# Edge sort of a GNN + MoE kernel: histogram from two digits, ranks masked in PSUM, 15 scatters per chunk, fill issued early

### Which function is being tuned?

```python
def reference(x, src, dst, edge_weight, ...):            # 12500 nodes x 256, 200000 edges
    h = layernorm(x) @ gnn_weight
    x = x + segment_sum(edge_weight[:, None] * h[dst], src, 12500) + gnn_b
    xn = layernorm(layernorm(x)) * gamma + beta
    top_vals, top_idx = top_k(xn @ Wr + br, 2)           # 8 experts
    w_full = scatter(softmax(top_vals), top_idx)
    for e in range(8):
        y = y + (gelu(xn @ W1[e] + b1[e]) @ W2[e] + b2[e]) * w_full[:, e, None]
    return x + y
```

### What was edited?

The count takes each edge's bin as two digits (13 highs, 8 lows). VectorE writes one-hots of both for a quarter of the edges at a time, laid out by the edge's place in a group of 8, and a matmul of the two gives all pairs; VectorE masks the pairs of the same place and sums, and 8 transposes put the table in the shape it had. The casts go to ScalarE. In the sort, the triangular matrix carries 8192 on its diagonal, so that an edge's own bin stands 8192 higher in PSUM; ScalarE evicts with a Relu and a bias of -8192, and the two products on VectorE go. A further matmul with the identity per group, together with a changed second matrix, restores the sum. The digits of the position are chosen so that one scatter takes 128 runs in a row, and 15 instead of 16 scatters hold a chunk. The zero fill and the load of the first nodes no longer stand behind the address tables, and the first chunk is ranked while these are made.

```diff
+HIGHS = -(-BINS // CHAINS)
+QCH = NCH // QUARTERS
+QOCT = QCOLS // CHAINS
...
+SCATS = -(-(CHUNK * P + BINS * (RUN - 1)) // (P * RUN))
+assert SCATS <= 2 * RPH
+MASK = 8192.0
+assert HI * LO <= MASK
...
-            sp.wait_ge(s_zero, 2)
+            sp.wait_ge(s_zero, 1)
             fill_grid = runs_out.rearrange("(p t) w -> p (t w)", p=P)
             for k in range(FILLS):
                 sp.dma_start(fill_grid[:, k * FILLW:(k + 1) * FILLW], fill).then_inc(s_fill, 16)
             sp.dma_start(h_rows[0:1, :], fill[0:1, 0:D]).then_inc(s_fill, 16)
-            sp.dma_start(expert_in[ZERO_AT:ZERO_AT + EROWS, :].rearrange("(p t) d -> p (t d)", p=P),
-                         empty[:, :, :].rearrange("p t d -> p (t d)")).then_inc(s_zeroed, 16)
...
-            sp.wait_ge(s_tables, 1)
             sp.wait_ge(s_cast, 6)
             load_nodes(0)
+            sp.wait_ge(s_zero, 2)
+            sp.dma_start(expert_in[ZERO_AT:ZERO_AT + EROWS, :].rearrange("(p t) d -> p (t d)", p=P),
+                         empty[:, :, :].rearrange("p t d -> p (t d)")).then_inc(s_zeroed, 16)
+            sp.wait_ge(s_tables, 1)
...
+            g.iota(steps_hi[:, :], [[P * RPH * RUN, 2], [RUN, P]], base=0, channel_multiplier=0,
                    allow_small_or_imprecise_dtypes=True).then_inc(s_numbers, 1)
-            g.iota(run_no[:, :, :], [[P * RPH, 2], [1, RPH]], base=0, channel_multiplier=RPH,
+            g.iota(ramp_run, [[P, RPH], [P * RPH, 2], [1, P]], base=0, channel_multiplier=0,
...
-                    held(pool, "pool", s_rec, done(REC, "addr", 2 * i + b))
-                    held(pool, "pool", s_rec_row, 2 * i + b + 1)
-                    for h in range(2):
-                        for r in range(RPH):
-                            pool.indirect_dma_start(
-                                out=runs_out[:, :],
-                                out_offset=bass.IndirectOffsetOnAxis(ap=addr[:, b, h * RPH + r:h * RPH + r + 1], axis=0),
-                                in_=rec_out[:, b, h, r].rearrange("p w c -> p (w c)"), in_offset=None,
-                                bounds_check=NRUN - 1, oob_is_err=False).then_inc(s_scat[b], 16)
+                    held(pool, "pool", s_rec, done(REC, "w", 2 * i + b))
+                    held(pool, "pool", s_rec_row, 2 * (2 * i + b) + 2)
+                    for r in range(SCATS):
+                        pool.indirect_dma_start(
+                            out=runs_out[:, :],
+                            out_offset=bass.IndirectOffsetOnAxis(ap=addr[:, b, r:r + 1], axis=0),
+                            in_=rec_out[:, b, r // RPH, r % RPH].rearrange("p w c -> p (w c)"), in_offset=None,
...
+            for q in range(QUARTERS):
+                pe.wait_ge(s_quarter, q + 1)
+                for jj in range(QCH):
+                    j = q * QCH + jj
+                    at = j % 8 * LC
+                    for g in range(CHUNK // CHAINS):
+                        o = jj * (CHUNK // CHAINS) + g
+                        last = mm(bank[j // 8][0:HC, at:at + LC], highs[:, q % 2, o].rearrange("p h c -> p (h c)"),
+                                  lows[:, q % 2, o].rearrange("p l c -> p (l c)"),
+                                  start=g == 0, stop=g == CHUNK // CHAINS - 1, skip_group_check=True)
+                last.then_inc(s_hist, 1)
+            pe.wait_ge(s_diag, 2)
+            for l in range(CHAINS):
+                last = nc.tensor.transpose(bank[4 + l // 4][0:CROWS, l % 4 * HC:(l % 4 + 1) * HC], by_digit[:, l, :],
+                                           ident[0:HC, 0:HC])
+            last.then_inc(s_turned, 1)
...
-            for j in range(NCH):
-                pe.wait_ge(s_hot, j + 1)
-                for g in range(GRPS):
-                    last = mm(counts(g % 2), seen[:, P - 1 - j:2 * P - 1 - j], hist_hot[j % 2][:, g],
-                              start=j == 0 and g < 2, stop=j == NCH - 1 and g >= GRPS - 2, skip_group_check=True)
-                last.then_inc(s_hist, 1)
...
+            pe.wait_ge(s_base, 1)
+            def start_chunk(n):
+                held(pe, "pe", s_hot, n + 1)
+                held(pe, "pe", s_row_of, n + 1)
+                for b in range(2):
+                    for w in range(2):
+                        mm(counts(b), pick_row[0:CROWS, :], base16[:, w, b], start=w == 0, stop=False, skip_group_check=True)
+            def rank(g):
+                mm(counts(g % 2), tri_m[:, :], hot[:, g], start=False, stop=False, skip_group_check=True).then_inc(s_rank, 1)
+            def count(n, g):
+                pe.wait_ge(s_evac, GRPS * n + g + 1)
+                mm(counts(g % 2), rest_m[:, :], hot[:, g], start=False, stop=False, skip_group_check=True)
+                mm(counts(g % 2), ident_b[:, :], hot[:, g], start=False, stop=False, skip_group_check=True)
+            def count_rank(n, g):
+                count(n, g)
+                rank(g + 2)
...
+            start_chunk(0)
+            rank(0)
+            rank(1)
+            for g in range(GRPS - 2):
+                count_rank(0, g)
...
-                a.copy(place[:, g], counts(g % 2)).then_inc(s_evac, 1)
+                a.activation(place[:, g], counts(g % 2), ACT.Relu, bias=mask[:, 0:1]).then_inc(s_evac, 1)
...
+                a.copy(addr[:, b, :], addr_all[:, bass.ds(j, 1), :].rearrange("p a r -> p (a r)")).then_inc(s_rec_row, 1)
...
+            for q in range(QUARTERS):
+                cols = slice(q * QCOLS, (q + 1) * QCOLS)
+                act.wait_ge(s_bins, 3 * q + 3)
+                for to, of in ((high16, high_i), (low16, low_i), (bins16, tmp_sb)):
+                    a.copy(to[:, cols], of[:, cols]).then_inc(s_digits, 1)
...
             def bins_of(q):
                 cols = slice(q * QCOLS, (q + 1) * QCOLS)
                 dve.wait_ge(s_src[q], 32 if q == QUARTERS - 1 else 16)
-                link(v.tensor_scalar(tmp_sb[:, cols], src_sb[:, cols], 7, None, ALU.arith_shift_right))
-                link(v.tensor_copy(bins16[:, cols], tmp_sb[:, cols]))
...
+                v.tensor_scalar(high_i[:, cols], src_sb[:, cols], 10, None, ALU.arith_shift_right).then_inc(s_bins, 1)
+                v.tensor_scalar(low_i[:, cols], src_sb[:, cols], 7, CHAINS - 1, ALU.arith_shift_right,
+                                ALU.bitwise_and).then_inc(s_bins, 1)
+                v.tensor_scalar(tmp_sb[:, cols], src_sb[:, cols], 7, None, ALU.arith_shift_right).then_inc(s_bins, 1)
+            def digit_hots(q):
+                cols = slice(q * QCOLS, (q + 1) * QCOLS)
+                dve.wait_ge(s_digits, 3 * q + 2)
+                if q >= 2:
+                    dve.wait_ge(s_hist, q - 1)
+                for to, of, n in ((highs, high16, HIGHS), (lows, low16, CHAINS)):
+                    wide = [P, QOCT, n, CHAINS]
+                    last = v.tensor_tensor(to[:, q % 2], numbers8[:, 0:n, :].unsqueeze(1).broadcast_to(wide),
+                                           of[:, cols].rearrange("p (g c) -> p g c", c=CHAINS).unsqueeze(2).broadcast_to(wide),
+                                           ALU.is_equal)
+                last.then_inc(s_quarter, 1)
...
+            link(v.scalar_tensor_tensor(out=tri_m[:, :], in0=ident[:, :], scalar=MASK, in1=tri[:, :], op0=ALU.mult, op1=ALU.add))
+            link(v.tensor_copy(ident_b[:, :], ident[:, :]))
+            link(v.tensor_tensor(rest_m[:, :], rest[:, :], ident[:, :], ALU.subtract))
+            link(v.scalar_tensor_tensor(out=rest_m[:, :], in0=ident[:, :], scalar=-MASK, in1=rest_m[:, :], op0=ALU.mult, op1=ALU.add))
+            link(v.memset(mask[:, :], -MASK))
+            for q in range(QUARTERS):
                 bins_of(q)
-                hist_chunks(q * per, (q + 1) * per)
-            bins_of(2)
+            digit_hots(0)
+            digit_hots(1)
...
+            digit_hots(2)
+            v.tensor_scalar(src_sb[:, :], src_sb[:, :], P - 1, None, ALU.bitwise_and).then_inc(s_recs, 1)
+            digit_hots(3)
...
+            def own_counts(a, z):
+                for k in range(a // 8, -(-z // 8)):
+                    m = min(8, z - 8 * k)
+                    last = v.tensor_tensor(own_chain[:, 8 * k:8 * k + m],
+                                           bank[k][0:HC, 0:m * LC].rearrange("p (j l c) -> p j l c", j=m, l=CHAINS),
+                                           same_chain[0:HC].rearrange("p (l c) -> p l c", c=CHAINS).unsqueeze(1)
+                                           .broadcast_to([HC, m, CHAINS, CHAINS]), ALU.mult)
+                link(last)
+                link(v.tensor_reduce(by_digit[:, :, a:z].rearrange("p l j -> p j l"), own_chain[:, a:z], AX_X, ALU.add))
+                v.sem_inc(s_diag, 1)
+            dve.wait_ge(s_hist, QUARTERS - 1)
+            own_counts(0, 16)
+            dve.wait_ge(s_hist, QUARTERS)
+            own_counts(16, NCH)
...
+            v.sem_inc(s_base, 1)
+            dve.wait_ge(s_digits, 3 * QUARTERS)
+            chunk_hot(0)
...
```

(146 more changed lines are left out.)

20 lines of the change are left out of this document (6 added, 14 removed).

### What did one profiled run look like?

How to read it: one execution, slowest core, us unless ns; L and a number is a source line. 1 busy time by engine, 2 the same in 40 slices (tenths; PEclk the granted TensorE clock), 3 DMA queues, 4 the chain that set the end, 5 groups by cost and what they waited for, 6 DMA issues and landing times.

```text
span 4269.3 us, 63761 instructions
## 1 busy us (share of the span) xinstructions
PE 3071.6 (72%) x15672; PEld 1938.7 (45%) x15673; DVE 2845.5 (67%) x6737; ACT 851.9 (20%) x1745; POOL 2867.7 (67%) x2607
## 2 busy tenths in 40 slices
PE   6676777774776776767777677777775444999994
PEld 3354445443333333333333333333433444888984
DVE  8899999994555555555555555555545774777773
ACT  0234443431000000000000000000002663444442
POOL 0077777787777777777777777777772775555553
PEclk9688888886666666776666766767655556999997
DMA  0123111011333333333333333333378433555556
GB/s 27 51 92 108 56 35 35 26 37 41 105 105 103 104 105 104 105 105 102 105 105 107 107 106 106 107 106 106 107 88 181 147 106 110 90 92 90 94 91 162
DMA packets 222959, 401.31 MB, mean 94 GB/s; under 512 B 54167, under 2 KB 155340, under 8 KB 220356
## 3 DMA queue, kind: packets, MB, share of 16 engines
q0 software_dynamic: 137216, 282.92, 28.0%
q1 hardware_dynamic: 78020, 100.02, 7.7%
q10 hardware_dynamic: 7552, 16.78, 1.1%
HBM read 303.88 MB, written 108.73 MB: 97 GB/s over the span
## 4 chain that ended last, share of the span: by engine, by line
PE 48%; DVE 19%; issue 19%; POOL 6%; DMA 3%; DVEq 2%; ACT 0%; SPq 0%; POOLq 0%; ACTq 0%
PE psum L857 32%; PE psum L901 11%; POOL expert_in L659 3%; DVE lovals L1419 2%; POOL rows L644 2%; DVE rows L1402 2%; DVE lohot L1490 2%; PE psum L757 1%; DMA rows<-h_rows,fold 1%; DMA sums<-rows,node_st 1%; DVE hot L1234 1%; DVE fold L1385 1%; DVE place L1381 1%; DVE place L1383 1%; DVE acc L1499 1%
## 5 line engine op out<-in xcount | busy, mean ns | idle before, releaser
L857 PE MATMUL psum<-rows,lohot 128*128 128x256 f32 x3456 | 1598.5, 583 | 610.4 <-DVE lohot L1490 350.8
L644 POOL DMA_INDIRECT rows<-h_rows,fold x1728 | 1659.7, 960 | 550.4 <-issue 465.2
L857 PEld LDWEIGHTS psum<-rows,lohot 128*128 128x128 f32 x3456 | 781.3, 269 | 1406.0 <-DVE lohot L1490 721.8
L1499 DVE TENSOR_TENSOR acc<-acc,psum 128x256 f32 x1728 | 727.9, 421 | 819.5 <-PE psum L857 804.8
L620 POOL DMA_INDIRECT runs_out<-rec_out,addr x448 | 640.6, 1430 | 383.1 <-issue 375.7
L1490 DVE TENSOR_SCALAR lohot<-ramp,fold 128x128 f32<-128x128 f32 x1728 | 618.2, 363 | 168.9 <-issue 162.9
L683 POOL DMA_INDIRECT sums<-rows,node_st x212 | 333.6, 1574 | 297.0 <-DVE rows L1763 216.9
L1107 ACT CAST fold<-psum 128x32 int32<-128x32 f32 x54 | 10.1, 186 | 2096.8 <-PE psum L840 2061.2
L659 POOL DMA_INDIRECT expert_in<-rows,slot_st x196 | 226.5, 1156 | 125.9 <-issue 63.2
L757 PE MATMUL psum<-lovals,rows 128*128 128x192 bf16 x3136 | 288.0, 247 | 30.4 <-DVE lovals L1419 30.3
L901 PE MATMUL psum<-acc,late 128*128 x2544 | 286.5, 273 | 6.5 <-DVE late L1748 6.5
(11 more groups left out here) (248 smaller groups left out, 2800.9 us busy)
## 6 DMA issues: line engine op xcount, KB each, us to landing
rows<-h_rows,fold POOLq DMA_INDIRECT x1728, 2.8
late<-expert_in SPq DMA_DIRECT2D x106, 260.0 KB, 3.0
sums<-acc SPq DMA_DIRECT2D x7, 1792.0 KB, 15.8
out_dram<-sums SPq DMA_DIRECT2D x4, 3125.0 KB, 26.3
acc<-in_x_dram SPq DMA_DIRECT2D x13, 896.0 KB
h_rows<-late SPq DMA_DIRECT2D x42, 256.0 KB
acc<-in_L_ffn_W_dram ACTq DMA_DIRECT2D x16, 512.0 KB, 8.7
weight_pairs<-acc ACTq DMA_DIRECT2D x8, 1024.0 KB, 5.2
```

The lines of the kernel that those rows point to most:

```text
L644: pool.indirect_dma_start(out=rows[:, slot_k, :], out_offset=None, in_=h_rows[:, :], in_offset=bass.IndirectOffsetOnAxis(ap=rec_idx[:, b, ...
L857: mm(bank[k % 4][:, 0:D], pick[:, k % 4, :], rows[:, k % PER, :], start=True, stop=True).then_inc(s_sum, 1)
L1499: v.tensor_tensor(at, at, bank[k % 4][:, 0:D], ALU.add).then_inc(s_acc, 1)
```

### How long did it take before?

| what | value |
|---|---|
| time, median of 3 (lowest to highest) | 4274.35 us (4266.06 to 4274.41) |
| the profiled execution, its span | 4271.35 us, 4269.3 us |
| busy over the span | PE 72%, DVE 67%, POOL 67%, ACT 20% |
| 0 to 100 us (counting): DVE, PE busy | 86.8 us, 69.3 us |
| 600 to 700 us (sort): DVE, PE, POOL, ACT busy; granted clock | 96.6, 78.1, 79.5, 42.9 us; 0.80 |
| 1200 to 1300 us (gather): DVE, PE, POOL busy; granted clock | 53.9, 67.7, 76.2 us; 0.64 |

### Faster or slower?

Faster: a run takes 2.3% less time than it did.

The changed kernel takes 4174.41 us (median; 4173.83 to 4175.20) against 4274.38 us: a ratio of 0.9769, 95% interval 0.9752 to 0.9786. It is 100 us faster.

A forecast was written before the change was run, and what follows sets the result against it. VectorE's counting was taken to set the start, and VectorE, closely followed by GpSimd, the sort. The start's 72 us and the sort's 59 us (2.1 us times 28) gave 4274 - 72 - 59 = 4143 us, range 4100 to 4190.

The forecast's parts named there:

- The start was to become 72 us shorter: Before the sort: shorter count, and load and first ranks overlapping the address tables, make the start about 72 us shorter.
- The size of the digit one-hots: Count on VectorE: the two digits need 8,232 elements per quarter of the edges, 4.5 us, 18 us in all.
- The count with its masks and transposes: Count before the sort: smaller one-hots remove 66 us; masking the counts and the transposes put some 8 us back.
- Load and first ranks behind the address tables: Start, after the count: load and first ranks overlap the tables, which should save about 15 us more.
- VectorE was to lose about 2.9 us of work per chunk: Sort: VectorE loses two products of about 1.57 us and a small copy, gains one short step; about 2.9 us net.
- What the added matmuls on TensorE take back: Sort: 14 more matmuls share TensorE's queue with ranks and spreading, and VectorE waits for spread pieces; 0.8 us per chunk.
- GpSimd as a second limit near the same place: Sort: fifteen scatters need 26.0 us per chunk, so GpSimd becomes a second limit close to VectorE's.
- The gathers were not to change: Gathers after the sort get the same data in the same order and should not change.
- The way to the slower side: High one-hots: comparing half floats into bf16 at half rate costs 226 us, kernel near 4370 us; chance of slower 0.06.

### Why was the prediction right?

The prediction was 4143 us with 4100 to 4190; 4174 us were measured, inside the range. The steps that it named moved the time, but the gain was 100 us and not 131. In the two profiled executions the sort gave 18 us less than forecast, the gathers took 12 us more, and the start gave 4 us less, where two errors cancelled.

The main cause of the gain is the count by two digits. With the old count put back alone, the kernel took 4235.9 us instead of 4174.4: the digits give 61 of the 100 us. The masked ranks come next: with the two products back on VectorE and the rest of the change kept, the kernel took 4203.1 us, so they give 29 us (34 by the ratios to the kernel before beside it). The early fill and load give 11 us (4185.5 us with both put back behind the tables), and fifteen scatters instead of sixteen 10 to 15 us (4184.4 us with the sixteenth back). Each was undone alone, so they need not add up to the 100 us, and come to 111.

- The start was to become 72 us shorter; the first node statistics moved from 164.3 to 96.0 us, 68 us. The size of the digit one-hots, 4.5 us per quarter, was 4.4 us. That the sum came so near is in part luck, as two of its terms were off and cancel. The count with its masks and transposes was to give 58 us (66 less 8), and VectorE had the table 67 us earlier, at 42.4 instead of 109.4 us. Load and first ranks behind the address tables were to give 15 us more; from the table to the first statistics it took 53.6 us instead of 54.9, so 1 us. The load no longer stands there (with fill and load put back the kernel took 11 us more), but the first chunk's ranks, taken as hidden, are not hidden: TensorE runs them first, and VectorE's work on the tables stands behind them from about 63 to 74 us. Putting them behind the tables' small matmuls was not tried.
- VectorE was to lose about 2.9 us of work per chunk. Its busy time in the sort fell from 798.8 to 717.8 us, 2.9 us for each of 28 chunks.
- What the added matmuls on TensorE take back was put at 0.8 us per chunk, and this term was mis-sized. Before VectorE overwrites a piece of the position's one-hots it waits for TensorE to have moved the old one; this wait rose from 11.9 to 52.2 us, 1.4 us per chunk, and first statistics to first gather fell from 875.2 to 834.5 us, 41 us and not 59. The prediction named the cause, the added matmul in the queue that also moves the pieces: without that matmul the wait was 19.9 us.
- One cost was not seen at all: as an activation with a bias the eviction takes 0.59 us instead of 0.49, in the same loop. With the plain copy the interval from first statistics to first gather was 15 us shorter.
- GpSimd as a second limit near the same place was right. With a sixteenth scatter VectorE kept its cadence (744.9 us from first to last statistics against 743.6), but GpSimd fell behind, and the first gather followed the last statistics after 104.8 us instead of 90.9. Without the identity matmul the chain went over to the scatters with fifteen of them, and the interval fell by only 23 us, where first to last statistics fell by 31.
- The gathers were not to change. They took 2214 us from first to last instead of 2202, and GpSimd's own 1728 gather instructions 1673.7 us instead of 1659.7. Why is open. With any one part of the change undone they took 2208 to 2214 us, so none of the four parts tried (count, fill, masking, sixteenth scatter) explains it alone.
- The way to the slower side, half rate for comparing half floats into bf16, did not come: the step took 2,022 ns before and after.

### What carries over to other kernels?

A one-hot over n values costs n elements per item, while two one-hots of digits and a matmul of their product cost about twice the root of n: 21 instead of 98 here. On a serial stretch nearly the whole difference counted: 66 us less of one-hots by their sizes, 61 us less time. Work taken from the busiest engine and put into a loop between two others is paid where those two meet: count the length of that loop's round, with every added matmul and operand, and see what stands behind it in the same queue. Before such a step, look up how far the third engine is from its limit; here it was 23 us, and that bounds what removing the new wait could give. An engine just over its limit can leave the cadence of the others as it is for a while; its lag shows at the end of the stage, 14 us with the sixteenth scatter here.

### What was not expected of the hardware?

The eviction of 128 x 392 from PSUM took 486 ns (median) as a copy and 587 ns as an activation with Relu and a bias from SBUF, 101 ns more. The Trainium skill, "ScalarE: Activation LUTs", under "What ACT_TABLE_LOAD costs", states that each operand of one value per partition adds about 93 ns to an activation; the 101 ns here agree with it, though here the copy became an activation with Relu as well. An estimate from the Trainium skill's figure is that an immediate bias would save about 0.09 us per eviction, which was not tried.

The clock of TensorE differs between the two chunks of a pair. After 5.4 us of waiting for new one-hots, up to 625.5 us, its matmuls of 392 columns follow each other at 0.33 us until 632.0 us, the level of 1.2 GHz (granted clock 0.50 from 630 to 632 us), and then at 0.17 us, that of 2.4 GHz. In the other chunk, from 652.3 us, it had not stopped for them, and they follow at 0.17 us from the start. Over the sort TensorE stopped for new one-hots 27 times before the change, 181.6 us in all, and 14 times after it, 107.3 us; the granted clock rose from 0.83 to 0.88.

Scatters on GpSimd take from 0.97 to 2.88 us for the same work. Lines of the timeline after (start, length, engine, instruction):
```profile
653.78 0.98 POOL L663 DMA_INDIRECT runs_out<-rec_out,addr  x1 [0.30 <-issue]
...
656.59 2.02 DVE L1495 TENSOR_TENSOR rows<-steps_hi,hi 128x3584 bf16<-128x3584 f16 x1
...
657.08 2.38 POOL L663 DMA_INDIRECT runs_out<-rec_out,addr  x1 [0.30 <-issue]
```
The scatter that began inside a high one-hot took 2.38 us, and the one beside short VectorE steps 0.98 us. Of all 420, the 64 that began while VectorE did nothing took 0.97 to 0.98 us, and the 24 that began inside a chunk's one-hot of 3.02 us took 2.75 to 2.88 us. The Trainium skill, "SBUF — State Buffer", under "Who interferes with whom", states that a VectorE instruction with two SBUF inputs contends with a GpSimd instruction that reads SBUF, as its second input comes through a read interface that the two share, and that only one of them holds the shared ports at a time. These times agree with it, but no run here took the one-hots away to show it.
